# A recurrent block and a channel-mixing block on eight cores: taps read from PSUM, another order of the products of the first group, other engines for the rounding of operands

## The diff under test

Group A: the rounding of W_i and its low part are made in two pieces, by input channel, each beside one block of the first half's transposed input, and the first product of u stands between the transposes of the two halves in place of four idle matmuls. The low part of the transposed input is taken from PSUM. Behind u comes the gate's product (in psB), then k and r; the input gate goes to psA. The taps read u from PSUM, so there is no copy of u; ScalarE writes only the first term of y, three tokens are kept in `u_tail`, and GpSimd adds what group B needs of them. The input gate's passes for the last output channels come after the other passes over the first two blocks, and wait for the last tap. The exponential inside softplus is a power on GpSimd. ScalarE takes over the rounding of y, W_k and W_r and the normalising of B; VectorE takes over the rounding of the mixed inputs of B (with tiles of their own) and the square of alpha of B. The gate of B is copied out of PSUM and its Gelu comes last on ScalarE, in one table with the tanh; 9 table loads become 7. More weights are loaded early, the last product's passes of group B have another order, and the last store is issued by ScalarE. The number of matmuls for the products is unchanged.

```diff
-        k_psum = [psC, psB]
-        r_psum = [psB, psA]
-        ig_psum = [psB, psA]
-        rg_psum = [psA, psB]
-        v_psum = [psC[:, :, :], psB[:, 0:KD, :]]
+        u_psum = psA
+        gate_psum = psB
+        k_psum = [psC, psA]
+        r_psum = psB
+        ig_psum = [psA, psB]
+        rg_psum = [psB, psA]
+        v_psum = [psC[:, :, :], psA[:, 0:KD, :]]
...
+            def project_u_high(n, k):
                 if n == 0:
-                    pe.wait_ge(w_hi_ready["Wi"], 1)
+                    pe.wait_ge(w_hi_ready["Wi"], k + 1)
+                pe.wait_ge(xt_hi_ready, XT_STEP[n] + k + 1)
+                half_passes(n, w_hi, xt_hi, k, start=(k == 0))
...
                 if g == A:
                     pe.wait_ge(w_hi_ready[name], 1)
-                for k in range(KH - 1):
+                    pe.wait_ge(u_tail_ready, 1)
+                for c in range(LATE):
+                    pe.wait_ge(conv_tap[0][c], g + 1)
+                for k in range(LATE):
                     pe.wait_ge(y_hi_ready[k], g + 1)
-                    passes(w_hi, k)
+                    passes(w_hi, k, range(LATE))
                 if g == A:
                     pe.wait_ge(w_lo_ready[name], 1)
-                for k in range(KH - 1):
-                    passes(w_lo, k)
-                pe.wait_ge(y_hi_ready[KH - 1], g + 1)
-                passes(w_hi, KH - 1)
-                passes(w_lo, KH - 1)
+                for k in range(LATE):
+                    passes(w_lo, k, range(LATE))
+                pe.wait_ge(conv_tap[0][LATE], g + 1)
+                if g == A:
+                    pe.wait_ge(u_tail_ready, 2)
+                for k in range(LATE):
+                    passes(w_hi, k, [LATE])
+                    passes(w_lo, k, [LATE])
+                pe.wait_ge(y_hi_ready[LATE], g + 1)
+                passes(w_hi, LATE, range(KH))
+                passes(w_lo, LATE, range(KH))
...
-                    if g == A and c == 0:
-                        pe.wait_ge(z_lo_ready, 1)
+                        pe.wait_ge(zB_hi_ready[k], 1)
+                        onto(0, w_hi, z_hi, k)
+                        onto(0, w_lo, z_hi, k)
+                    for k in range(K - 1):
+                        onto(1, w_hi, z_hi, k)
+                        onto(1, w_lo, z_hi, k)
                     for k in range(K):
-                        if g == B and c == 0:
-                            pe.wait_ge(zB_lo_ready[k], 1)
-                        e = onto(c, w_hi, z_lo, k, stop=(k == K - 1))
+                        pe.wait_ge(zB_lo_ready[k], 1)
+                        e = onto(0, w_hi, z_lo, k, stop=(k == K - 1))
+                    e.then_inc(ready, 1)
+                    onto(1, w_hi, z_hi, K - 1)
+                    onto(1, w_lo, z_hi, K - 1)
+                    for k in range(K):
+                        e = onto(1, w_hi, z_lo, k, stop=(k == K - 1))
                     e.then_inc(ready, 1)
...
             pe.wait_ge(setup_pool, 2)
             keep_warm(WARM_UP)
             transpose_half(0)
-            keep_warm(KEEP_WARM)
+            project_u_high(0, 0)
             transpose_half(1)
-            project_u_half(0)
-            project_u_half(1)
+            project_u_high(0, 1)
+            project_u_weight_low(0)
+            project_u_low(0)
+            project_u_high(1, 0)
+            project_u_high(1, 1)
+            project_u_weight_low(1)
+            project_u_low(1)
+            project_gate(A)
             project_k(A)
             project_r(A)
-            project_gate(A)
             input_gate(A)
             transpose_B()
             recurrence_gate(A)
@@ -556,47 +593,64 @@
                 act.wait_ge(w_loaded[name], 16)
...
+            def round_weight_part(name, k):
+                _, K, n = WCOL[name]
+                act.wait_ge(w_loaded[name], 16)
+                nc.scalar.activation(whole(w_hi, name)[:, k * n:(k + 1) * n], raw[name][:, k * n:(k + 1) * n],
+                                     ACT.Copy).then_inc(w_hi_ready[name], 1)
...
+            def normalise(chunk, g, tiles):
+                act.wait_ge(shift_ready, chunk - 1)
+                for j in tiles:
+                    nc.scalar.activation(xn[:, j, :], x_in[g][:, j, :], ACT.Identity, scale=rstd[:, j:j + 1],
+                                         bias=shift[:, j:j + 1]).then_inc(xn_ready[chunk], 1)
...
+            def begin_y(g, c):
+
                 act.wait_ge(u_ready[c], g + 1)
-                nc.scalar.activation(u[:, c, at:at + T], u_psum[g][:, c, :], ACT.Copy)
                 if g == B:
                     act.wait_ge(iy_ready, 1)
-                nc.scalar.activation(y[:, c, :], u_psum[g][:, c, :], ACT.Identity,
+                nc.scalar.activation(y[:, c, :], u_psum[:, c, :], ACT.Identity,
                                      scale=pcol("conv_w", c * TAPS + HALO), bias=pcol("conv_b", c)
-                                     ).then_inc(u_taken[c], 1)
-
-            def gelu_gate(g):
-                act.wait_ge(gate_ready, g + 1)
-                if g == B:
-                    act.wait_ge(w_lo_ready["Wi"], 1)
-                    act.wait_ge(w_lo_ready["Wg"], 1)
...
+            def take_gate_B():
+                act.wait_ge(gate_ready, 2)
+                act.wait_ge(w_lo_ready["Wi"], KD)
+                act.wait_ge(w_lo_ready["Wg"], 1)
+                nc.scalar.activation(z[B][:, :, :], gate_psum[:, :, :], ACT.Copy).then_inc(gate_taken, 1)
+
+            def gelu_gate_B():
+                act.wait_ge(gate_taken, 2)
+                nc.scalar.activation(z[B][:, :, :], z[B][:, :, :], ACT.Gelu).then_inc(gelu_ready, 1)
...
             preload_table(ACT.Sqrt, 0)
             deviation(0)
             deviation(1)
-            take_xt_high(0)
-            round_weight("Wi")
-            take_xt(0)
-            take_xt_high(1)
-            take_xt(1)
+            for k in range(KD):
+                take_xt_high(0, k)
+                round_weight_part("Wi", k)
+            for k in range(KD):
+                take_xt_high(1, k)
             round_weight("Wg")
-            preload_table(ACT.Exp, 1)
-            act.wait_ge(minus_lam_ready, 1)
-            nc.scalar.activation(sp[:, 1, :], sp[:, 0, :], ACT.Exp).then_inc(setup_act, 1)
+            take_xt(0, half_tokens[0])
+            take_xt(1, half_tokens[1])
+            preload_table(ACT.Gelu, 1)
             act.wait_ge(p_loaded, 16)
             for c in range(KH):
-                take_u(A, c)
+                begin_y(A, c)
+            round_weight("lru_Wi")
+            gelu_gate_A()
+            high(A, 0)
+            high(A, 1)
             square_k(A)
-            round_weight("lru_Wi")
+            round_weight("lru_Wg")
             tanh_receptance(A)
-            round_weight("lru_Wg")
-            preload_table(ACT.Gelu, 2)
-            gelu_gate(A)
-            preload_table(ACT.Exp, 3)
+            high(A, 2)
+            round_weight("W_k")
+            round_weight("W_r")
+            round_weight("Wo")
             act.wait_ge(bias_ready, 2)
+            normalise(2, B, range(TT))
             for c in range(KH):
                 tanh_input_gate(A, c)
-            take_xt_B()
-            round_weight("Wo")
+            take_xt_high_B()
+            take_xt(2, slice(0, T))
+            preload_table(ACT.Exp, 2)
             act.wait_ge(decay_ready, 1)
             for c in range(KH):
                 tanh_recurrence_gate(A, c)
                 decay(A, c)
...
-            preload_table(ACT.Sqrt, 4)
+                begin_y(B, c)
+            square_alpha_A()
+            preload_table(ACT.Sqrt, 3)
             beta(A, slice(0, KH)).then_inc(beta_ready, 1)
-            preload_table(ACT.Gelu, 5)
-            gelu_gate(B)
-            act.wait_ge(xk_ready, 2)
-            nc.scalar.activation(xt_hi[:, :, :], xk[:, :, :], ACT.Copy).then_inc(xk_hi_ready, 1)
-            act.wait_ge(xr_ready, 2)
-            nc.scalar.activation(xt_lo[:, :, :], xr[:, :, :], ACT.Copy).then_inc(xr_hi_ready, 1)
-            preload_table(ACT.Exp, 6)
+            high(B, 0)
+            high(B, 1)
+            preload_table(ACT.Exp, 4)
+            high(B, 2)
+            take_gate_B()
             act.wait_ge(w_lo_ready["lru_Wi"], 1)
             for c in range(KH):
                 tanh_recurrence_gate(B, c)
                 decay(B, c)
             act.wait_ge(w_lo_ready["lru_Wg"], 1)
             tanh_input_gate(B, 0)
-            square_alpha(B)
             tanh_input_gate(B, 1)
-            preload_table(ACT.Sqrt, 7)
+            preload_table(ACT.Sqrt, 5)
             for c in range(KH):
                 beta(B, slice(c, c + 1)).then_inc(betaB_ready[c], 1)
             square_k(B)
-            preload_table(ACT.Exp, 8)
+            preload_table(ACT.Gelu, 6)
             tanh_input_gate(B, 2)
             tanh_receptance(B)
+            gelu_gate_B()
             act.wait_ge(ig_ready[KH - 1], 2)
             for c in range(KH):
```

(132 more changed lines are left out.)

221 lines of the change are left out of this document (120 added, 101 removed).

## The program it belongs to

```python
def _hawk_forward(x, Wg, Wi, conv_w, conv_b, lru_Wi, lru_bi, lru_Wg, lru_bg, lam, Wo):   # D = 256, H = 384
    gate = jnp.einsum('bsd,hd->bsh', x, Wg)
    u = jnp.einsum('bsd,hd->bsh', x, Wi)
    y = causal_depthwise_conv(u, conv_w) + conv_b          # 4 taps
    ig = jax.nn.sigmoid(jnp.einsum('bsh,gh->bsg', y, lru_Wi) + lru_bi)
    rg = jax.nn.sigmoid(jnp.einsum('bsh,gh->bsg', y, lru_Wg) + lru_bg)
    alpha = jnp.exp(-8.0 * jax.nn.softplus(lam) * rg)
    beta = jnp.sqrt(1.0 - alpha ** 2 + 1e-06)
    xbeta = beta * ig * y
    h = linear_scan(alpha, xbeta)                          # h[t] = alpha[t] * h[t-1] + xbeta[t]
    return jnp.einsum('bsh,dh->bsd', jax.nn.gelu(gate, approximate=False) * h, Wo)

def _ffn(x, W_r, W_k, W_v, mu_r, mu_k):
    x_prev = shifted_by_one_token(x)
    xr = mu_r * x + (1.0 - mu_r) * x_prev
    xk = mu_k * x + (1.0 - mu_k) * x_prev
    r = jax.nn.sigmoid(jnp.einsum('btc,dc->btd', xr, W_r))
    k = jnp.einsum('btc,dc->btd', xk, W_k)
    return r * jnp.einsum('btc,dc->btd', jnp.square(jax.nn.relu(k)), W_v)

def reference(x, ...):                                     # x: (8, 1024, 256) float32
    xn = _layernorm(x, axis=-1)
    return x + _hawk_forward(xn, ...) + _ffn(xn, ...)
```

## The kernel as it stood

| | before |
|---|---|
| time, median of 3 runs | 84.91 us |
| time, lowest and highest | 84.71, 85.23 us |
| span of the profiled execution, slowest core | 82.3 us (82.0 to 82.3 over the cores) |
| granted TensorE clock, mean of a die's cores | 0.999 and 0.998 |
| TensorE busy with matmuls | 76.2 us (93%) |
| VectorE busy | 71.8 us (87%) |
| ScalarE busy | 61.3 us (74%), 11.5 us of it nine table loads |
| GpSimd busy | 15.1 us (18%) |
| DMA | 6.36 MB |
| share of TensorE in the chain that ended last | 79% |

### Profiler output for the unedited kernel

The page is one execution under the profiler, slowest core; times in us unless marked ns, Lnnn a source line. Parts: engine busy times, 40 slices in busy tenths (PEclk is TensorE's granted clock), DMA queues, the critical chain, the costliest instruction groups (busy, mean ns, idle before and its releaser), DMA issues.

```text
span 82.3 us, 996 instructions; the slowest of 8 cores (82.0 to 82.3 us)
## 1 busy us (share of the span) xinstructions
PE 76.2 (93%) x334; PEld 58.7 (71%) x334; DVE 71.8 (87%) x114; ACT 61.3 (74%) x85; POOL 15.1 (18%) x38
## 2 busy tenths in 40 slices
PE   2977899999999999999999999999999999999940
PEld 2976897444788888888864788888888874688810
DVE  0177899899999995999999999999999999999830
ACT  6015996979799649997999998999999999144000
POOL 4004007889896600000000000000000000000000
PEclk9999999999999999999999999999999999999999
DMA  0950800476672108960000000000000000000273
GB/s 8 275 163 7 304 14 3 124 215 158 266 201 57 71 0 222 216 244 22 0 0 0 0 8 0 0 0 0 0 0 0 0 0 0 0 0 0 113 269 127
DMA packets 3140, 6.36 MB, mean 77 GB/s; under 512 B 448, under 2 KB 704, under 8 KB 3136
## 3 DMA queue, kind: packets, MB, share of 16 engines
q1 hardware_dynamic: 3136, 6.31, 26.0%
HBM read 5.26 MB, written 1.05 MB: 77 GB/s over the span
## 4 chain that ended last, share of the span: by engine, by line
PE 79%; DVE 9%; DMA 4%; ACT 2%; issue 1%; DVEq 0%
PE psB L314 31%; PE psA L314 28%; PE psC L314 9%; PE psB L508 5%; PE psC L508 5%; DMA x_in<-x 4%; DVE stats L717 2%; DVE xk L767 2%; DVE xt_lo L750 2%; DVE xr L759 1%; PE psC L355 1%; ACT w_hi L557 1%; DVE xn L733 1%; ACT std L562 1%; ACT xt_hi L570 1%
## 5 line engine op out<-in xcount | busy, mean ns | idle before, releaser
L787 DVE SCALAR_TENSOR_TENSOR y<-u,par,y 128x512 f32<-128x512 f32 x18 | 12.6, 745 | 0.3 <-ACT y L590 0.3
L645 ACT ACT_TABLE_LOAD x9 | 11.5, 1283 | 0.9 <-PEq L1017 0.7
L314 PE MATMUL psA<-xt_hi,w_hi 128*128 128x256 f32 (+1 forms) x24 | 7.3, 373 | 0.0
L314 PE MATMUL psA<-y_hi,w_hi 128*128 128x512 f32 x18 | 7.1, 394 | 0.0
L314 PE MATMUL psA<-xt_lo,w_hi 128*128 128x512 f32 (+1 forms) x28 | 7.0, 343 | 0.0
L314 PE MATMUL psA<-y_hi,w_lo 128*128 128x512 f32 x18 | 7.0, 389 | 0.0
L314 PE MATMUL psB<-ident 128*128 128x128 f32 x28 | 5.3, 366 | 1.5 <-POOL minus_half L968 1.5
L314 PE MATMUL psA<-xt_hi,w_lo 128*128 128x256 f32 (+1 forms) x24 | 6.5, 340 | 0.0
L314 PEld LDWEIGHTS psB<-ident 128*128 128x128 f32 x28 | 5.0, 278 | 1.5 <-POOL minus_half L968 1.5
L717 DVE BATCH_NORM_STATS2 stats<-x_in 128x6 f32<-128x256 f32 x8 | 2.9, 414 | 3.0 <-DMA x_in<-x 3.0
L956 POOL TENSOR_SCALAR sp<-sp 128x3 f32<-128x3 f32 x6 | 5.3, 877 | 0.5
(11 more groups left out here) (134 smaller groups left out, 197.6 us busy)
## 6 DMA issues: line engine op xcount, KB each, us to landing
x_in<-x SPq DMA_DIRECT2D x4, 256.0 KB, 3.2
x_in<-x_t SPq DMA_DIRECT2D x2, 512.0 KB, 6.6
z<-weights SPq DMA_DIRECT2D x2, 384.0 KB, 4.3
w_full<-weights SPq DMA_DIRECT2D x3, 256.0 KB, 2.7
out_t<-acc SPq DMA_DIRECT2D x3, 256.0 KB, 2.4
a<-weights SPq DMA_DIRECT2D x1, 576.0 KB, 4.6
hb<-weights SPq DMA_DIRECT2D x1, 576.0 KB, 4.8
w_full<-weights SPq DMA_DIRECT2D x1, 384.0 KB, 4.1
```

Source lines behind the costliest of these rows:

```text
L314: return nc.tensor.matmul(dst, lhs, rhs, start=start, stop=stop)
L645: nc.scalar.activation(table_probe[:, 1 + n:2 + n], table_probe[:, 0:1], function)
L787: V.scalar_tensor_tensor(out=y[:, c, :], in0=u[:, c, at:at + T], scalar=pcol("conv_w", c * TAPS + n), in1=y[:, c, :], op0=ALU.mult, op1=AL ...
```

## Measured

The kernel now needs 12.3% more time.

The changed kernel takes 94.98 us (median of 4 runs, 94.89 to 95.17) where the kernel before, measured beside it, takes 84.81 us (84.58 to 85.23): a ratio of 1.123, 95% interval 1.114 to 1.131. It is slower by 10 us. In every one of its executions some pairs of cores ran at a lower clock; the kernel before had such cores in one of the 31 executions made of it in this study (95.27 us), the others took 84.1 to 85.5 us.

What follows compares the result with a forecast made beforehand. TensorE was taken to bound the kernel from 13.85 to 79.1 us. Terms -1.1 + 0.8 + 0.3 - 0.2 gave -0.2 us, about -0.5 us with shorter PSUM taps: 84.4 us, range 83.2 to 85.8.

Steps and rivals of the forecast that it cites:

- the 65 us of matmuls from 13.85 us on: TensorE's chain up to 79.1 us: nothing but matmuls with hardly a gap, products unchanged, so gain only before and after it.
- The start: Before 13.85 us: u's first pass about 0.9 us earlier and a gate that needs no xk, yielding about 1.1 us.
- The time of k in group A: Behind u: the gate takes 4.1 us and k 3.4 us, so r is wanted near 20.2 us.
- The wait for xr: Ahead of r: VectorE's mixing for k, six taps and two mixings for r end near 21 us; 0.6 to 1.0 us lost.
- The second wait: Ahead of the input gate: the last channel's taps end near 26.8 us, wanted near 26.5 us; 0.2 to 0.5 us lost.
- A further 0.3 us of gain: Taps from PSUM a little shorter than 0.745 us would shrink both waits, taking the sum from -0.2 to about -0.5 us.
- The end: After 79.1 us: the last Gelu, 1.46 us and a table load, fills most of ScalarE's spare 3.0 us; reordered passes hide the rest.
- The last store: At the kernel's end: issuing it from a second queue gives perhaps 0.2 us.
- The strongest way to a loss: Taps holding psA delay B's recurrence gate and A's input gate; last Gelu delays z; 0.8 us each, 86.1 us; slower: 0.18.

## Afterwards

### Why the prediction was wrong

The prediction said 84.4 us, within 83.2 to 85.8, and gave a chance of 0.18 to a loss of over 1%; measured are 94.98 us.

**The main cause.** TensorE's granted clock fell to 0.81 on four of the eight cores, between 12 and 13 us, and stayed there for the other 80 us. In one and the same execution the cores at full clock ended after 82.6 to 83.8 us and the four others after 91.9 to 92.9 us. On a core at 0.81 the products of 27 matmuls took 7.09 us, against 6.12 us before the change, and those of eight fp32 matmuls 4.20 against 3.43 us; summed over the list, the last product ended 11.0 us later (89.82 against 78.86 us). Of that the lower clock made nearly all; 0.6 us was a wait of that core alone, for W_g's low part, and core 0, without it, still took 92.5 us. With the four idle matmuls put back and nothing else, the undisturbed executions took 84.2 to 85.3 us: the clock, and not the rest of the change, is what cost the 10 us. The value is 13/16 of full speed (0.8125 in the trace's clock records), a third level beside half and full clock. The Trainium skill, "TensorE: Matmul & The Clock Gate", Part 1, tells of a peak-current limiter that takes the whole die to 13/16 after a third core of it has started dense matmuls, and holds it there while the load lasts. The value agrees with this case's trace (0.8125), and so does that it lasted through the load, 80 us. That the whole die falls does not agree: in several executions only two neighbouring cores fell, as cores 6 and 7 in one with the idle matmuls put back (0.838 and 0.838, six others at 0.99 to 1.00). That a peak current is behind it is the page's account, and no run here measured a current.

**The step that failed.** The prediction took the 65 us of matmuls from 13.85 us on as fixed, because the products were left as they were, and so looked for gain and loss only at the two ends and in new waits. The number of matmuls in the products was indeed unchanged; their durations were not. Those durations held for a clock of 1.00, and nothing in the sum asked whether the new start would keep it. The prediction did not weigh at all that the diff takes four idle matmuls out of the start.

**Which part of the change brings it.** The runs found one part that matters most. With the four idle matmuls back between the transposes and u, and nothing else, the lower clock came in 2 of 11 executions where the changed kernel had it in 4 of 4, and the median was 84.80 us. But those matmuls aren't the whole account. Taken out of the kernel before, they cost 1.4% (85.29 us), by half clock for about 3 us on four cores, and never brought 0.81. With them and the second transposes back in front of u, which then ran as one unbroken series of 36 matmuls, 0.81 came in 5 of 6. Each of the other suspects fell when it was undone alone: the early loads (still 4 of 5), softplus on GpSimd (4 of 4), the gate's product right behind u (5 of 5, on four cores with the clock falling before anything behind u had run). Two idle matmuls in the middle of u only moved the fall into the 15th microsecond. With the start put back and with neither the early loads nor GpSimd beside u, it still came in 2 of 4.

So no single part is the cause by itself. How u runs survived every undoing, and so did the changed work of ScalarE and VectorE beside it, which no run put back. From 8 to 12 us TensorE's weight loads were busy for 4.00 us on the four cores that fell in the changed kernel, and for 3.36 to 3.84 us in the kernel before, where u began 0.8 to 1.1 us later on the same four cores and waited once for W_i's low part. A fuller and earlier u is the likeliest part, and the shift of the fall by two idle matmuls points at it, but it is argued and not shown. The weight loads do not separate the cores: cores 2 and 4 of the same execution had 4.00 us as well and kept the clock; with the start put back the cores that fell had 3.87 to 3.96 us and the others 3.83 to 3.92 us; with k in front of the gate one fell at 3.84 us. And the kernel with the four idle matmuls back has the same full u on seven of its cores and kept its clock in nine executions of eleven. Why those matmuls ahead of u help, why moving the second transposes ahead of all of u undoes that, and whether the rest of the change has a share, stays open. Restoring the wait inside u in the changed kernel was not tried.

**The rest of the sum.** On a core at full clock the reckoning can be checked. It foresaw half a microsecond of gain and there was next to none; several terms were off and in part cancelled each other.
- The start was to yield 1.1 us, and yielded 1.2 us. TensorE's first matmul of u began at 7.76 us and not at 8.92 us, and the gate, which did not have to wait for xk, began at 12.62 us where k had begun at 13.85 us.
- The time of k in group A was taken as 3.4 us, which is that of r; k took 3.67 us before the change and 3.59 us after it.
- The wait for xr was put at 0.6 to 1.0 us. VectorE did the taps and the mixing in the order foreseen, the mixing ended at 20.60 us, and TensorE waited 0.41 us, less than foreseen.
- The second wait, for the last channel's taps in front of the input gate, was put at 0.2 to 0.5 us and did not appear: those taps ended at 25.5 us and not at 26.8 us, and the 27 matmuls took 6.17 us against 6.12 us.
- A further 0.3 us of gain was put on taps that read PSUM being shorter than the 745 ns of taps that read SBUF. No row showed that; they took 740 ns, which over the nine taps of group A is 0.05 us.
- So the input gate began at 24.4 us, 0.65 us earlier than before, a lead that lasted up to the last product (74.40 against 75.00 us).
- The end gave it back. The last product took 4.46 us and not 4.09 us, since z's parts came late behind the last Gelu: a third of a microsecond that the prediction had as hidden by the new order. The last store, issued by ScalarE at 79.67 us, was over at 82.6 us, 2.9 us later; before, SyncE issued it at 79.9 us and the span ended at 82.3 us, 2.4 us later. The prediction had 0.2 us of gain there. These are single executions of each kernel.

Together that is next to nothing: with the idle matmuls back the kernel stood at 1.004 (0.9999 to 1.0076) of the kernel before. A change of this size moved work among four engines and won 0.6 us in the middle, and the ends took it.

**The rival.** The strongest way to a loss was seen in TensorE waiting for PSUM that the taps still held, and in the last Gelu delaying z, 0.8 us each, at 86.1 us (84.4 and twice 0.8 make 86.0). On core 4, at full clock, the trace shows no wait of a matmul for the taps to release PSUM, and z's delay cost 0.37 us. The loss came from somewhere that a sum of durations and waits doesn't look at.

### What to carry to other kernels

When a diff changes what TensorE does ahead of a long list of products, look at the granted clock as a term of the sum: 0.81 from 12 us on cost 10 us here, while behind u the longest wait of TensorE on core 4, at full clock, was 0.4 us. Four matmuls that compute nothing went with a kept clock here in nine executions of eleven, so take such matmuls out only with the clock of every core in view, and judge by several executions, since the fall comes in some and not in others. Compare first the cores of one execution: where equal programs differ by 10 us, the schedule isn't what differs.

### What was not expected of the hardware

- The clock has a third level, 0.8125, that came on pairs of neighbouring cores (0 and 1, 2 and 3, 4 and 5, 6 and 7), on one to four pairs, and lasted to the end of the kernel, in the traces of the two kernels with k in front of the gate with a stretch of some 3 us at half clock in between on six of the ten cores that fell. In the changed kernel with k in front of the gate it stayed at 0.81 through 3 us in which TensorE was busy for 0.03 us.
- At 0.81 the products of eight full fp32 matmuls took 1.22 times as long (4.20 against 3.43 us), those of 27 rounded ones 1.16 times (7.09 against 6.12 us).
- Which pairs fell changed from one execution to the next of the same kernel: cores 0, 1, 6 and 7 in two executions of the changed kernel, cores 0 to 3 in the other two.
- In the changed kernel's profiled execution no core that had been at half clock between 7.5 and 12.5 us (3 and 5) fell to 0.81, nor did its neighbour (2 and 4), while both pairs without such a core did. The kernel with two idle matmuls inside u shows the same (cores 1 and 5 at half clock, pairs 2 and 3, 6 and 7 fell). With k in front of the gate, core 1 was at half clock up to 12.1 us and fell to 0.81 with core 0 at 28.8 us, so it is no safeguard for the whole kernel. No run tested it.
- In the kernel before, TensorE's matmuls never paused from 13.85 to 79.1 us, and 30 of its 31 executions kept the full clock. Its weight loads were less busy there than in u: on core 4 at most 3.40 us of each 4 us from 20 to 76 us, against 4.00 us beside u in the changed kernel.
